# A fused attention and expert kernel: block table in pieces, blocks over eleven steps, fewer rank matmuls

**Profile.** How to read it: one execution, slowest core, us unless ns; L and a number is a source line. 1 busy time by engine, 2 the same in 40 slices (tenths; PEclk the granted TensorE clock), 3 DMA queues, 4 the chain that set the end, 5 groups by cost and what they waited for, 6 DMA issues and landing times.

```text
span 3969.3 us, 68266 instructions
## 1 busy us (share of the span) xinstructions
PE 3518.9 (89%) x20095; PEld 2537.9 (64%) x20095; DVE 2716.6 (68%) x8353; ACT 2229.3 (56%) x5364; POOL 1510.3 (38%) x1794
## 2 busy tenths in 40 slices
PE   2329999999999999999999999999999999999660
PEld 1215666677766777677767776677767776777450
DVE  6866666666677777777776777677777777677344
ACT  1124555556565666566666666566656665666442
POOL 0010222212233444343544344444444454444557
PEclk6658999999999999999999999999999999999755
DMA  6634344233322222122212221222213221322361
GB/s 220 226 102 131 124 157 159 83 118 113 102 87 61 76 72 66 39 79 76 77 27 80 76 75 47 61 73 75 68 38 80 74 77 30 82 77 74 93 171 35
DMA packets 275369, 355.30 MB, mean 90 GB/s; under 512 B 91900, under 2 KB 256268, under 8 KB 273164
## 3 DMA queue, kind: packets, MB, share of 16 engines
q1 hardware_dynamic: 232952, 251.75, 22.5%
q0 software_dynamic: 33792, 51.97, 4.9%
q10 hardware_dynamic: 8256, 47.22, 3.1%
HBM read 278.60 MB, written 185.43 MB: 117 GB/s over the span
## 4 chain that ended last, share of the span: by engine, by line
PE 73%; DVE 10%; issue 5%; ACT 3%; POOL 2%; DMA 1%; SPq 0%; ACTq 0%; DVEq 0%; POOLq 0%
PE turned L1238 24%; PE tops L1205 13%; PE scores L1228 10%; PE scores L1229 10%; DVE maxima L1491 4%; PE ps_block L1298 3%; PE ps_block L1289 2%; PE tops L1247 2%; PE tops L1212 2%; PE ps_block L1281 2%; PE turned L1271 1%; DVE query L1482 1%; PE tops L1387 1%; POOL probs L955 1%; PE turned L1254 1%
## 5 line engine op out<-in xcount | busy, mean ns | idle before, releaser
L995 ACT ACTIVATE probs<-scores 128x384 f32<-128x384 f32 x2904 | 1380.6, 491 | 939.6 <-PE scores L1229 856.2
L1491 DVE TENSOR_REDUCE maxima<-tops 128x1 f32<-128x512 f32 x2112 | 1387.6, 686 | 539.2 <-PE tops L1205 517.1
L1228 PE MATMUL scores<-query,keys 100*128 100x384 f32 x2904 | 1040.8, 358 | 0.0
L1205 PE MATMUL tops<-keys,next_q 100*128 100x512 f32 (+1 forms) x2376 | 977.9, 425 | 52.2 <-DVE maxima L1491 44.4
L1238 PE MATMUL turned<-probs,values 128*64 128x384 f32 x5808 | 1022.7, 491 | 0.0
L1229 PE MATMUL scores<-query,keys 128*128 128x384 f32 x2904 | 991.2, 341 | 0.0
L889 POOL DMA_INDIRECT expert_rows<-split,places x528 | 520.0, 985 | 887.0 <-DVE split L1530 688.9
L1238 PEld LDWEIGHTS turned<-probs,values 128*64 128x64 f32 x5808 | 405.1, 137 | 475.5 <-issue 445.1
L1229 PEld LDWEIGHTS scores<-query,keys 128*128 128x128 f32 x2904 | 553.0, 190 | 102.9 <-issue 0.3
L1205 PEld LDWEIGHTS tops<-keys,next_q 100*128 100x128 f32 x2376 | 444.6, 192 | 226.2 <-DVE maxima L1491 146.7
L1228 PEld LDWEIGHTS scores<-query,keys 100*128 100x128 f32 x2904 | 557.9, 192 | 17.5 <-issue 17.1
(11 more groups left out here) (175 smaller groups left out, 3868.1 us busy)
## 6 DMA issues: line engine op xcount, KB each, us to landing
w_in<-expert_weights SPq DMA_DIRECT2D x336, 192.5 KB
rows_in<-expert_rows SPq DMA_DIRECT2D x336, 128.0 KB
expert_out<-rows_out SPq DMA_DIRECT2D x384, 64.0 KB
keys<-expert_weights ACTq DMA_DIRECT2D x48, 192.5 KB, 2.7
expert_rows<-split,places POOLq DMA_INDIRECT x528
out<-result SPq DMA_DIRECT2D x88, 96.0 KB, 2.2
fetched<-expert_out,places POOLq DMA_INDIRECT x462
probs<-expert_rows SPq DMA_DIRECT2D x48, 128.0 KB
```

Of the source, the lines that this page charges most:

```text
L995: nc.scalar.activation(probs[:, i, :], scores[t % SCORES][:, 0:CHUNK], ACT.Exp).then_inc(S["p_done"], 1)
L1205: mm = nc.tensor.matmul(tops[k % 2][:, to:to + w], next_q[0:E1, r % 2, t * P:(t + 1) * P], keys1[0:E1, p * SEQ + a:p * SEQ + a + w], start ...
L1228: nc.tensor.matmul(to, keys1[0:E1, cols], query1[0:E1, at], start=True, stop=False)
L1491: ins = nc.vector.tensor_reduce(maxima[:, t, j:j + 1], tops[k % 2][:, :], AX.X, ALU.max)
```

**Starting point.**

| | before |
|---|---|
| median of 3 executions | 3967.7 us (3966.94 to 3969.76) |
| the profiled execution, its own time / its span | 3971.3 us / 3969.3 us |
| TensorE matmuls (PE) busy | 3518.9 us, 89% |
| weight loads (PEld, they overlap PE) | 2537.9 us, 64% |
| VectorE (DVE) busy | 2716.6 us, 68% |
| ScalarE (ACT) busy | 2229.3 us, 56% |
| GpSimd (POOL) busy | 1510.3 us, 38% |

**Task.**

```python
h = _L0_tok_ref(x, ...)                      # batch norm, 3x3 depthwise conv, linear
h = jnp.concatenate([h, txt], axis=1)        # 8 x 4224 x 64
h = h + _L0_attn_ref(_layernorm(h), ...)
h = h + _L0_ffn_ref(_layernorm(h), ...)

def _L0_attn_ref(x, Wq, bq, Wk, bk, Wv, bv, beta):
    Q, K, V = x @ Wq.T + bq, x @ Wk.T + bk, x @ Wv.T + bv   # einsums in the original
    attn = jnp.einsum('bse,bte->bst', Q, K) / sqrt_d
    # bias[s, t] = sum over n of beta[n] * cos(2 pi |s - t| / T[n]), T = 24, 720
    scores = jax.nn.softmax(attn + bias[None, :, :], axis=-1)
    return jnp.einsum('bst,bte->bse', scores, V)

def _L0_ffn_ref(x, gate_w, gate_b, w1, b1, w2, b2, gamma, beta):
    topk_vals, topk_idx = jax.lax.top_k(x @ gate_w + gate_b, 2)
    topk_w = jax.nn.softmax(topk_vals, axis=-1)
    h = jax.nn.relu(jnp.einsum('bsh,ehf->bsef', x, w1) + b1)
    expert_out = jnp.einsum('bsef,efh->bseh', h, w2) + b2
    ...
    y = x + moe                              # weighted sum of the two chosen experts
    # layer norm of y, times gamma, plus beta
```

**Patch.** The table is made a step later, in three pieces that lie between the maxima of that step. The blocks of all batches but the last two are spread over eleven steps instead of nine, two of them in the first step, from its tile 21 on. The pieces of `top` stand at other tiles. `rank` uses one wide matmul per tile, whose moving operand repeats the tile, where it used one for each later tile. TensorE waits for the keys of a new batch only in the first chunk that reads them. As blocks end later, gathers start two steps later, and 24 chunks instead of 22 are left for the tail. The first store of a batch's blocks waits for the gathers that still read its buffer; for the last batch this takes in two gathers of the tail.

```diff
-        TOPS_AT = (2, 3, 4, 5, 6, 7, 9, 10, 11, 12, 13, 14, 16, 17, 18, 20, 21, 22, 24, 25, 26, 27, 29, 30, 31)
+        TOPS_AT = (2, 3, 4, 6, 7, 8, 10, 11, 12, 13, 15, 16, 17, 19, 20, 22, 23, 24, 25, 26, 27, 29, 30, 31, 32)
...
         def table_batch(m):
-            b, c = divmod(m - 2 - (CHUNKS - 1), CHUNKS)
+            b, c = divmod(m - 2 - CHUNKS, CHUNKS)
             return b if c == 0 and 0 <= b < BATCH - 1 else None
...
         def block_steps(b):
-            return CHUNKS - 2
+            return CHUNKS if b < BATCH - 2 else CHUNKS - 2
+
+        FIRST_BLOCKS = 2
...
-                    cut = [b * TB + round(i * TB / of) for i in range(of + 1)]
+                    cut = [b * TB] + [b * TB + FIRST_BLOCKS + round(i * (TB - FIRST_BLOCKS) / (of - 1)) for i in range(of)]
...
-        C_TAIL = (BATCH - 2) * CHUNKS
-        assert c_chunk(STEPS - 1) == C_TAIL - 1
+        C_TAIL = c_chunk(STEPS - 1) + 1
         LAST = (BATCH - 1) * TB
-        TAIL_STEPS = 2 * CHUNKS + 2
+        C_STEPS = STEPS - C_TAIL
+        TAIL_STEPS = C_STEPS + 2
...
-            start = 14 if any(first_step(b) == m for b in range(BATCH)) else 0
+            start = 21 if any(first_step(b) == m for b in range(BATCH)) else 0
...
                 if j == 0 and b >= 2:
-                    sp.wait_ge(S["fetched"], (b - 1) * CHUNKS * GATHERS)
+                    sp.wait_ge(S["fetched"], min((b - 1) * CHUNKS, C_TAIL) * GATHERS)
+                    late = max(0, (b - 1) * CHUNKS - C_TAIL)
+                    for s in range(2):
+                        if (late + 1 - s) // 2:
+                            sp.wait_ge(S[f"fetched_tail{s}"], (late + 1 - s) // 2 * GATHERS)
...
+                if table_batch(m) is not None:
+                    first_loads(table_batch(m))
                 for k in blocks_at(m):
...
-                if table_batch(m) is not None:
-                    first_loads(table_batch(m))
...
-                if k == (WHOLE - 1) * NT and n >= 0 and n + CHUNKS < STEPS:
+                if k == (WHOLE - 1) * NT and n >= 0 and r % CHUNKS == 0:
                     pe.wait_ge(S["t_high"], (n + CHUNKS) * 2 + 2)
...
                 for t in range(NT):
-                    for to in range(t + 1, NT + 1):
-                        mm = nc.tensor.matmul(misc[:, to * EXPERTS:(to + 1) * EXPERTS], before[:, 1, :],
-                                              chosen[:, t, :], start=False, stop=t == NT - 1, skip_group_check=True)
+                    later = NT - t
+                    mm = nc.tensor.matmul(misc[:, (t + 1) * EXPERTS:(NT + 1) * EXPERTS], before[:, 1, :],
+                                          chosen[:, t:t + 1, :].broadcast_to([P, later, EXPERTS]),
+                                          start=False, stop=t == NT - 1, skip_group_check=True)
                 mm.then_inc(S["ranked"], 1)
...
+            TABLE_PART, TABLE_AT = (table_blocks, table_owners, table_rows), (2, 5, 8)
...
+                tb = table_batch(n)
                 for k in range(MAXES):
                     if nxt:
                         reduce(n + 1, k)
-                    if k == 2 and nxt:
+                    if k == 1 and nxt:
                         query_low(n + 1)
+                    if k in TABLE_AT and tb is not None:
+                        TABLE_PART[TABLE_AT.index(k)](tb)
...
                 add_update(n)
-                if table_batch(n) is not None:
-                    make_table(table_batch(n))
```

More of the change, by code:

```diff
@@ L666, in tail_chunk @@
         def tail_chunk(i):
-            return C_TAIL + i if 0 <= i < 2 * CHUNKS else None
+            return C_TAIL + i if 0 <= i < C_STEPS else None
         def spots(m):
             ks = blocks_at(m)
-            start = 14 if any(first_step(b) == m for b in range(BATCH)) else 0
+            start = 21 if any(first_step(b) == m for b in range(BATCH)) else 0
             at = {}
@@ L1571, in place, with table_blocks @@
                 link(nc.vector.tensor_copy(places[:, n % RING].rearrange("p k t -> p (k t)"), place_f[:]), False)
-            def make_table(b):
+            rows = slice(0, TB)
+            def table_blocks(b):
                 link = linked("table_dve", b * TABLE_OPS)
@@ L1576, in make_table @@
                     all_stored(dve, b - 2)
-                rows = slice(0, TB)
                 grid = [TB, EXPERTS, LIMIT_BLOCKS]
                 over = wide[rows].rearrange("p (e k) -> p e k", k=LIMIT_BLOCKS)
-                sums = wide[rows, 0:EXPERTS * EXPERTS].rearrange("p (e k) -> p e k", k=EXPERTS)
                 link(nc.vector.tensor_tensor(count[rows, 0, :], base[rows, :], first_base[rows, :], ALU.subtract))
@@ L1584, in make_table, with table_owners @@
                 link(nc.vector.tensor_reduce(blocks_of[rows, 0, :], over, AX.X, ALU.add))
+            def table_owners(b):
+                link = linked("table_dve", b * TABLE_OPS + 3)
+                sums = wide[rows, 0:EXPERTS * EXPERTS].rearrange("p (e k) -> p e k", k=EXPERTS)
                 link(nc.vector.tensor_tensor(sums, blocks_of[rows].broadcast_to([TB, EXPERTS, EXPERTS]), upto[rows], ALU.mult))
@@ L1588, in make_table, with table_rows @@
                 link(nc.vector.tensor_reduce(owner[rows], past[rows], AX.X, ALU.add))
+            def table_rows(b):
+                link = linked("table_dve", b * TABLE_OPS + 7)
                 link(nc.vector.tensor_tensor(past_blocks[rows], past[rows], blocks_of[rows, 0, :], ALU.mult))
@@ L1718, in _ @@
             mix_weights(STEPS - 1)
-            make_table(BATCH - 1)
+            for part in TABLE_PART:
+                part(BATCH - 1)
             for i in range(TAIL_STEPS):
```

**Outcome.** New time over old: 0.9748, so faster.

The changed kernel takes 3870.07 us (median of 4 executions, 3867.91 to 3870.84), the kernel before 3968.73 us in the same comparison. The ratio is 0.9748, with a 95% interval of 0.9736 to 0.976: 98.7 us are gone, where 38 were forecast. The profiled execution of the changed kernel has a span of 3868.2 us.

What follows compares the result with a forecast made beforehand. The prediction took TensorE to bound the main loop and another chain the end after about 3735 us. From 3968 us it took 29 for rank and 24 for waits, added 15 for the tail: 3930 us, between 3908 and 3952.

Steps and rivals of the forecast that it cites:

- rank: In each of 88 chunks, three of seven rank matmuls go, at 0.11 us each: about 29 us saved.
- the table: Main loop: seven tables made in one go, up to 3.3 us each, explain half the waits; in pieces most goes.
- the first store: Tail: the last batch's first block store must wait for two gathers, VectorE's third bias for that store: some 11 us lost.
- the term for waits: Main loop: TensorE waits 40 us for the maxima; table in pieces, shorter runs and fewer blocks per step save 24 us.
- Runs and spread: Main loop: shorter runs with fewer blocks per step take some of the remaining 0.3 us waits, within the 24 us.
- The tail: After the main loop: 11 us lost at the first store, about 4 us by extra chunks: 15 us lost.

**Why the prediction was wrong.**

It forecast 3930 us and the kernel takes 3870. The direction was right, and so were the mechanisms of rank, of the table and of the first store. What failed is one step, the size of the term for waits: the 40 us that the profile lists as TensorE's waits for the maxima were taken as all there was to gain, 24 us of them as saved, and of these only some 4 for the new places of the pieces of `top` (the scores of which VectorE takes the maxima) and for spreading the blocks. The first brought 36 us, the second 42 in the main loop.

**The main cause.** The main loop is bound by TensorE, and in it TensorE lost far more time to waits than the profile lists as waits. The change made the loop 122.5 us shorter. 29 us of that are matmuls that are no longer done; the other 93 us are shorter pitches of the matmuls that stayed. Summed over the loop from start to next start, 59 us of them lie behind the second score matmul of a tile and 12 behind the matmuls of blocks, where waits stand; 24 lie behind the first score matmuls and the pieces of `top`, whose pitch grows after a wait and at the lower clock (the last section has both); some 3 us went the other way. Undone one at a time in the changed kernel, the parts cost 35.7 us (the old places of the pieces of `top`), 29.0 us (six rank matmuls), 17.3 us (blocks over nine steps: 42 lost in the loop, 22 won back in the tail) and 16.7 us (the table in one go). They add up to 98.7 us, as measured, but partly by luck: no run puts the five blocks back into the first step of the changed kernel, and the blocks' whole new order, worth 23.8 us alone in the kernel before, would make the sum 105.2. So the parts overlap, and their prices are not exact shares.

**Rank, right.** Three matmuls fewer at 0.11 us in 88 chunks were put at 29 us. With the six narrow matmuls put back alone the kernel took 3899.12 us, 29.0 more. The pitch from start to start was the right measure: single records are 0.26 us long, since they overlap.

**The table, right in size, partly by luck.** Of the 24 us for waits about 20 were the seven tables', half of the listed 40. Making the table in one go again cost 16.7 us (3886.78). But only 10 us of listed wait came back with it, since the pieces too hold TensorE for 1.1 to 1.6 us at each table; most of the rest goes with 34 instead of 3 us at the lower clock, which the prediction did not count.

**Runs and spread, the step that failed.** "TensorE waits 40 us for the maxima" was read as the most there was to gain, and some 4 us were left for shorter runs and fewer blocks per step. With only the old places of the pieces put back the kernel took 3905.73 us, 35.7 more; with only the blocks put back into nine steps the loop was 42.0 us longer. The 40 us are the sum of gaps between the shown end of a matmul and the start of the next. Here is TensorE in a step without blocks of the kernel before:

```profile
641.60 0.39 PE L1205 MATMUL tops<-keys,next_q 100*128 100x512 f32 x1
641.83 0.34 PE L1228 MATMUL scores<-query,keys 100*128 100x384 f32 x1
642.01 0.34 PE L1229 MATMUL scores<-query,keys 128*128 128x384 f32 x1
642.30 0.50 PE L1205 MATMUL tops<-keys,next_q 100*128 100x512 f32 x1
642.64 0.34 PE L1228 MATMUL scores<-query,keys 100*128 100x384 f32 x1
...
644.10 0.33 PE L1229 MATMUL scores<-query,keys 128*128 128x384 f32 x1
644.95 0.50 PE L1205 MATMUL tops<-keys,next_q 100*128 100x512 f32 x1 [0.53 <-DVE maxima L1491]
```

When nothing holds TensorE, a score matmul is followed by the next start 0.18 us later (641.83 to 642.01), although its record is 0.34 long. At 642.01 it took 0.29 us: 0.11 us of waiting, and no wait is listed, since the shown end lies behind the next start. At 644.10 it took 0.85, a wait of 0.67 us, and 0.53 are listed. Summed over the loop from the starts in the trace, the time beyond 0.175 us after the second score matmul of a tile was 118 us before and is 59 us after, whatever it waited for and at either clock; 81 us of it stood ahead of the pieces of `top` and 38 do now. Listed idle time ahead of them was 40 us and is 14. The Trainium skill, "Perfetto Trace Analysis", section "Tensor Engine Instruction (MATMUL, LD_WEIGHTS)", says that the profiler estimates a matmul's end from its size and a delay of the memory and does not observe it; the trace agrees, with records of 0.34 us at a pitch of 0.18.

**The crowded first step, not seen.** In the kernel before, the first step of a batch's blocks also put five blocks, fifteen stages, into the nineteen tiles from 14 on. It took some 47.6 us beside 38.34 for other steps with five blocks. By the starts, 4.0 of these 9 us lie between a second score matmul and a piece of `top`, where the table's stall stands, 1.9 behind the first score matmuls and the pieces, where the lower clock shows, and 2.7 ahead of the hidden and the second layers of the blocks. This last part shows, too small, in the list of TensorE's waits from 418 to 3700 us in the kernel before:

```profile
PE ps_block L1289 <- ACT block_t L1034: 7.0, 21, 0.4
PE ps_block L1281 <- DVE rows_out L1602: 3.9, 18, 0.2
PE ps_block L1298 <- ACT summed L1040: 3.9, 14, 0.3
```

21 and 14 are three and two in each of seven first steps: hidden and second layer wait for ScalarE's copies. The 18 of the middle row are one turn in each step with six blocks of the first six batches. The two rows of ScalarE are gone with the blocks' new order, alone or with the rest; with that order alone in the kernel before, the first steps took 41.5 us and the whole kernel 3944.97, 23.8 us less. In the changed kernel the spread has another use: there a sixth block in a step would cost 1.9 us (39.5 us beside 37.6 with five), because the next block's turn would wait for a bias that stands behind a maximum.

**The tail, right in kind, 5 us too small.** Predicted were 11 us for the first store that waits for two gathers, and 4 for the extra chunks; it lost 19.9. The first store came 11.4 us later, as said, but by the last store of the batch 8.8 us of this were left. The other 11.1 us are the extra chunks': only one of the two fell into the gap before the last batch's gathers. The other cost a full 8.4 us of GpSimd's pace, behind a root that waited for VectorE (until 3757.69), so that these gathers start 13.4 us after the last store is issued and not 2.3.

**What stays open.** The earlier low part of the query and the later wait for the keys were not tried alone. The kernel before lists 2.7 us of waits for the keys, in ten steps without blocks, and the changed kernel none. But those steps leave little for it: 34.75 us, with the 0.35 that the old rank adds and the 0.71 that the old places add, make 35.81 of the 35.85 before. Each part's price is known to some 6 us only, so their sum can't show what these two are worth.

**What to carry to other kernels.**

On TensorE, read waits from the pitch between starts, beside the same pair of instructions where nothing holds them; the listed idle time is a lower bound, here 40 us ahead of the pieces of `top` where the starts show 81. Where an engine off the critical path serves the bounding one from a few buffers, a burst of its other work, like a table of thirteen operations, stalls both; cut it into pieces and give the maxima short runs with other work between. Spread work evenly over the steps, and price what that pushes into the tail: here 42 us gained in the loop and 22 lost.

**What the hardware showed that was not expected.**

During the wait for a table (3.3 us, 2.7 at the last), or up to 1.3 us behind it, the granted clock of TensorE fell to its lower level (0.50, 1.2 of 2.4 GHz), at each of the seven tables of the kernel before. A window that is mostly such a wait, the window behind it, and TensorE's timeline in the second:

```profile
785.40:788.60 3.20, 0.41 (x3) 0.09 (x1) 2.86 (x18) 0.84 (x2) 2.12 (x3) 1.00 0.18 61
788.60:795.40 6.80, 6.32 (x18) 5.83 (x19) 4.98 (x8) 2.46 (x5) 1.73 (x3) 0.50 0.35 100
```

```profile
789.67 0.52 PE L1228 MATMUL scores<-query,keys 100*128 100x384 f32 x1
789.99 0.52 PE L1229 MATMUL scores<-query,keys 128*128 128x384 f32 x1
790.31 0.63 PE L1205 MATMUL tops<-keys,next_q 100*128 100x512 f32 x1
790.74 0.52 PE L1228 MATMUL scores<-query,keys 100*128 100x384 f32 x1
```

A tile with its piece of `top` then takes 1.07 us (789.67 to 790.74); at full clock the free pitches seen above add up to 0.59 (0.18, 0.18 and 0.23). In all 41 us of the loop before lay at 0.50, and 3.4 us of the loop after, behind a wait of 1.6 us. The Trainium skill, "TensorE: Matmul & The Clock Gate", section "HAM oscillation — how this bites in real kernels", describes such falls behind idle gaps and prices the loss at half of the time at the lower clock; by that rule, an estimate, it would be 20 us before. The runs bear out the fall, but not the price as a sum: with the table in one go again, 34 us lay at 0.50 and the listed wait rose by 10 us, and the kernel took only 16.7 us more. A reason that was not tested: VectorE takes 0.69 us for each maximum, so that at full clock too such a run would soon take longer than 0.59 us a tile.

A `top` that had to wait is also followed by a longer pitch: 0.34 us (642.30 to 642.64), where one that did not wait has 0.23 (641.60 to 641.83 in the same step). So a wait of 0.11 us cost 0.22. In the loop before, at full clock, 230 pieces that start over 0.2 us after a second score matmul have a median of 0.34 us to the next start, the 996 that start earlier 0.23; after it is 140 and 1028. The reason was not tested.

One price only moves. A tile straight behind the gate's matmuls or a block's second layer takes 0.26 us between its two score matmuls instead of 0.18; where a piece of `top` stands there that did not wait, it takes 0.31 us to the next start instead of 0.23.
